# A linear-attention block on one core: 25 instead of 12 dummy matmuls at TensorE's start, and six more ahead of the first k projection

## What was changed

The dummies ahead of the first transposes go from 12 to 25 matmuls, and a call for six more stands behind the one-column matmuls, ahead of the waits of the first k projection.

```diff
             pe.wait_ge(const_done, 2)
-            keep_busy(12)
+            keep_busy(25)
 
             pe.wait_ge(ident_done, 2)
             transpose_x(0)
...
             ins.then_inc(ck_mm_done, 1)
+            keep_busy(6)
             pe.wait_ge(w_hi_done, 2)
             pe.wait_ge(w_lo_done, 2)
             project_k(0, 0)
```

## The program it belongs to

```python
# x (8, 256, 256), cond (8, 256), 16 heads of 16, all fp32
xn = layer_norm(x, norm_g, norm_b)
q = softmax((xn @ Wq + bq).reshape(B, T, H, dh), axis=-1)
k = softmax((xn @ Wk + bk).reshape(B, T, H, dh), axis=1)
v = (xn @ Wv + bv).reshape(B, T, H, dh)
ctx = einsum('bnhd,bnhl->bhdl', k, v)
y = einsum('bnhd,bhdl->bnhl', q, ctx).reshape(B, T, D)
scale, shift = split(silu(cond) @ emb_W + emb_b, 2, axis=-1)
h = layer_norm(y, sn_g, sn_b) * (1.0 + scale) + shift
return x + cond * (silu(h) @ out_W + out_b)
```

## Where the time went without the edit

| | before |
|---|---|
| time, median of 3 (lowest to highest) | 112.07 us (112.06 to 112.16) |
| the profiled execution's own span | 111.6 us |
| TensorE matmuls, busy | 95.6 us (86%) |
| VectorE, busy | 80.7 us (72%) |
| ScalarE, busy | 55.7 us (50%) |
| GpSimd, busy | 49.9 us (45%) |
| mean granted TensorE clock | 0.963 |

### Profiler output for the unedited kernel

One profiled execution on the slowest core, in us unless ns is written; L12 is line 12 of the kernel. 1 busy time (PEld: TensorE's weight loads), 2 busy tenths in 40 slices (PEclk: granted clock), 3 DMA queues, 4 the chain that ended last, 5 costly groups with the idle time before them and its releaser, 6 DMA issues.

```text
span 111.6 us, 2276 instructions
## 1 busy us (share of the span) xinstructions
PE 95.6 (86%) x734; PEld 90.6 (81%) x734; DVE 80.7 (72%) x228; ACT 55.7 (50%) x122; POOL 49.9 (45%) x72
## 2 busy tenths in 40 slices
PE   6939999999988999999999999779849679779910
PEld 6939976899977999999999998679839569669910
DVE  0476343978799699699699699669963739999720
ACT  3548091337433953953953952560282596957000
POOL 6322000351456545545545548403900751929990
PEclk9985589999999999999999999999999999999997
DMA  3999950000000000000000000000000000051455
GB/s 62 288 369 373 416 238 0 6 3 0 0 0 0 3 6 0 0 0 0 0 0 0 0 6 0 0 0 0 3 0 6 3 0 0 0 188 43 151 188 188
DMA packets 4027, 7.08 MB, mean 63 GB/s; under 512 B 433, under 2 KB 1585, under 8 KB 3890
## 3 DMA queue, kind: packets, MB, share of 16 engines
q1 hardware_dynamic: 3872, 6.95, 17.5%
q10 hardware_dynamic: 146, 0.02, 0.1%
HBM read 4.87 MB, written 2.10 MB: 62 GB/s over the span
## 4 chain that ended last, share of the span: by engine, by line
PE 52%; DVE 17%; ACT 12%; POOL 6%; issue 5%; DMA 3%; POOLq 2%; DVEq 1%; ACTq 0%
PE ps_k L196 10%; PE ps_q L196 10%; PE ps_v L196 6%; POOL x_all L805 5%; PE ps_cb L273 5%; PE ps_t L252 3%; PE ps_y L283 3%; PE ps_x L210 3%; DMA x_all<-in_x 3%; ACT h_all L695 3%; DVE kmax L426 2%; PE ps_t L292 2%; DVE kbias L434 2%; DVE yhat L491 2%; ACT s_f L712 2%
## 5 line engine op out<-in xcount | busy, mean ns | idle before, releaser
L763 POOL TENSOR_TENSOR rstd<-ve,minus_half 128x2 f32<-128x2 f32 x16 | 11.2, 702 | 53.5 <-DVE ve L408 27.9
L657 ACT ACTIVATE xhat<-x_all,nmr,rstd 128x256 f32<-128x256 f32 (+1 forms) x16 | 8.7, 594 | 11.6 <-DVE nmr L415 11.5
L805 POOL TENSOR_TENSOR x_all<-o_g,x_all 128x512 f32 x8 | 11.6, 1485 | 2.1 <-DVE o_g L528 2.1
L673 ACT ACTIVATE ek<-ps_k,kbias 128x256 f32<-128x256 f32 x16 | 7.4, 470 | 10.2 <-DVE kbias L434 10.1
L690 ACT ACTIVATE eq<-ps_x 128x512 f32<-128x512 f32 x8 | 4.8, 600 | 15.4 <-PE ps_x L261 15.4
L792 POOL TENSOR_TENSOR x_all<-x_all,gob 128x512 f32<-128x512 f32 (+1 forms) x8 | 10.5, 1317 | 1.1 <-POOL gob L790 0.8
L196 PE MATMUL ps_k<-xt_hi,wk_hi 128*128 128x256 f32 x32 | 10.2, 319 | 0.0
L196 PE MATMUL ps_v<-wv_hi,xt_hi 128*128 128x256 f32 x32 | 10.0, 314 | 0.0
L196 PE MATMUL ps_q<-wq_hi,xt_hi 128*128 128x256 f32 x32 | 9.6, 301 | 0.0
L196 PE MATMUL ps_k<-xt_lo,wk_hi 128*128 128x256 f32 x32 | 9.5, 296 | 0.0
L196 PE MATMUL ps_k<-xt_hi,wk_lo 128*128 128x256 f32 x32 | 9.5, 296 | 0.0
(11 more groups left out here) (107 smaller groups left out, 299.9 us busy)
## 6 DMA issues: line engine op xcount, KB each, us to landing
out<-x_all SPq DMA_DIRECT2D x8, 256.0 KB, 2.0
x_all<-in_x SPq DMA_DIRECT2D x1, 1536.0 KB, 9.7
gate_bc<-in_cond SPq DMA_DIRECT2D x1, 1024.0 KB, 10.8
x_all<-in_x SPq DMA_DIRECT2D x2, 256.0 KB, 4.0
emb_sb<-in_emb_W SPq DMA_DIRECT2D x1, 512.0 KB, 6.2
wk_raw<-in_Wk SPq DMA_DIRECT2D x1, 256.0 KB, 3.2
wv_raw<-in_Wv SPq DMA_DIRECT2D x1, 256.0 KB, 5.2
wq_raw<-in_Wq SPq DMA_DIRECT2D x1, 256.0 KB, 5.4
```

What stands on the lines that cost most here:

```text
L657: ins = nc.scalar.activation(xhat[:, t, :], x_all[:, i, t, :], ACT.Identity, scale=rstd1[:, t:t + 1], bias=nmr1[:, t:t + 1])
L673: nc.scalar.activation(ek[:, h, :], ps_k[:, h, :], ACT.Exp, bias=kbias[:, h:h + 1], accum_out=ksum[:, h:h + 1]).then_inc(ek_done, 1)
L763: return nc.gpsimd.tensor_tensor(rstd[:, :], ve[:, :], minus_half[:, :], ALU.pow)
L805: nc.gpsimd.tensor_tensor(x_all[:, b, :, :], o_g[:, par, :, :], x_all[:, b, :, :], ALU.add).then_inc(res_done, 1)
```

## A guess before measuring

TensorE was taken to set the pace at the start. First k begins 0.95 us late, k and v at full clock give back 2.25 us: net gain 1.3 us, forecast 110.8 us, range 110.3 to 112.0.

## Measured

Slower: a run takes 1.2% more time than it did.

The changed kernel took 112.93 us (median of four, 112.69 to 113.08). So the change is slower by 0.8 us where 1.3 us less were forecast. The ratio of the comparison on record is 1.0121, with a 95% interval of 1.0065 to 1.0177; the two medians give 1.007, and the listed times do not show where the difference comes from. Yet the traced execution is 0.3 us shorter from first to last instruction, 111.3 against 111.6 us.

What follows compares the result with a forecast made beforehand.

Steps and rivals of the forecast that it cites:

- filling the gap ahead of the transposes: TensorE's 1.89 us idle before the transposes: filled, the clock holds, k and v take about 3.0 us instead of 5.22.
- the shift made here reaches the end: From the start to 25 us waits run almost wholly through TensorE, so the net 1.3 us should reach the kernel's end.
- The named way to a slower time: Gap filled, clock still cut near 11 us in one-column stretch, v at half speed: about 113.8 us; slower 0.13 chance.
- The term that was mis-sized: Ahead of the transposes: 13 added dummies are 26 passes of 0.106 us, 2.75 us, ending near 8.3 us.
- The step that failed outright: First k and v at full clock: about 3.0 us instead of the trace's 5.22, giving back 2.25 us, net 1.3.
- the six dummies delay k by their own length less a short wait: Ahead of first k: six dummies, 12 passes, take 1.28 us; k begins near 10.75 instead of 9.79 us.

## Looking back

### Why the prediction was wrong

**The main cause of the outcome.** The 25 dummies, and the six, hold back real work that is ready. In the changed kernel the normalised x is there at 7.1 us, and its transposes begin at 9.08 us, behind 8.16 us of dummies. With 18 dummies instead of 25 and nothing else altered, the transposes began at 7.52 us and the median time fell from 112.74 to 111.74 us; with 25 and without the six it fell to 112.19 us. What the dummies buy is real but no larger: the clock no longer falls early, and the first k and v projections take 2.82 us, against 5.22 us in the first trace of the kernel before and 4.41 us in a second. The two nearly cancel in the median of all executions on one occasion (112.74 us after, 112.68 us before; in spans 111.0 against 110.5 us, and 9 of the 35 executions of before carry up to 1 us more outside the span). Against the 16 shortest of those 35 (median 111.86 us) the change loses 1.0%.

**What held.** The forecast was that filling the gap ahead of the transposes keeps TensorE at 2.4 GHz through the first k and v projections, and that these then take about 3.0 us. The granted clock is 1.00 in every window from 6 to 16 us, and they took 2.82 us. That the shift made here reaches the end held to 0.1 us up to the last stores: in eight traces of six programs (25, 18 or 12 dummies, with or without the six), from the transposes of the second x to the last piece of the chain of waits it is 92.68 to 92.77 us. The named way to a slower time, a fall of the clock near 11 us in spite of the dummies, did not happen in either trace of the changed kernel.

**The term that was mis-sized.** The prediction priced the 13 added dummies as 26 passes of 0.106 us, 2.75 us in all, so that they end near 8.3 us. The 25 dummies lasted 8.16 us instead of 4.48 us, 3.68 us more, and ended at 9.25 us. The price takes the clock's rise from the one trace of before, at 4.34 us, where 15 passes went at half speed (0.213 us apart). In the changed kernel's trace the clock rose at 5.95 us, 23 passes went at half speed, and the eight more cost 8 x (0.213 - 0.112) = 0.8 us. The price of a pass at full speed was read from eight-column passes; the dummies go at 0.112 us, which is some 0.15 us more over 26 passes. From there on the sum is 0.9 us late and otherwise nearly right: k begins at 11.67 instead of 10.75 us, and against the first trace of before the second k begins 0.27 us earlier, not 1.3.

The rise differs between executions without any change: in eight traces it lies between 4.34 and 6.95 us, with 15 to 27 slow passes ahead of it, though the first dummy starts at 1.09 us in all eight. The Trainium skill says as much in "TensorE: Matmul & The Clock Gate", Part 1: what the gate looks at runs freely and does not start with the kernel, so the number of slow matmuls varies from run to run (6, 11 or 14 in its example). The traces agree in kind and spread wider than the 500 ns either way that the Trainium skill gives there: 2.6 us from first to last.

**The step that failed outright.** The prediction took one trace, with a span of 111.6 us and 6.8 us at half speed, for the kernel, and subtracted its gain from 112.07 us. In 35 later executions the kernel before took 110.74 to 114.18 us: spans of 111.4 to 112.5 us where the mean clock was 0.962 to 0.967, 110.3 to 111.6 us at 0.972 to 0.980, and 108.9 to 109.6 us at 0.984 to 0.991. In the first trace (0.963) the clock is low from 7.8 to 14.6 us; in a second one (0.974), of the middle group, only from 9.0 to 12.4 us. So the first trace showed the longer of the two falls, and a span from the slowest group. In the later executions its span goes with times of about 113.3 us, and times of 112.0 to 112.3 us with spans of 110.3 to 110.6 us. The measured 112.07 us and the traced 111.6 us thus do not describe the same kind of start (which spans the three timed executions had is not recorded, so this is argued and not shown; a fourth, of 113.16 us, fits the traced span). The gain of the long fall was subtracted from what is by all signs the time of an execution with a shorter one. Against the first trace of before the gain is 0.3 and 0.6 us (the changed kernel's two traced spans are 111.3 and 111.0 us); against the middle group the change loses some 0.5 us (111.0 against 110.5 us of median span), and against the fastest group, with little or no early fall by its clock, nearly 2 us (111.0 against 109.1). Of the 2.1 us between the forecast 110.8 and the measured 112.93 us, the mis-sized term makes 1.0 (a traced gain of 0.3 us and not 1.3); the other 1.1 us are about what an execution like the traced one takes above 112.07 us.

**A second point.** The prediction counted that the six dummies delay k by their own length less a short wait, and took that as part of a held clock's price. Behind 25 dummies there was nothing to buy with it: without the six, k began when its operands were there, after 0.72 us of idling, the traced clock stayed up through k and v, and the mean clock of all 10 executions is 0.986 or more.

**What stays open.** Why 12 dummies are enough in some executions and not in others is read from the clock's course in two traces and from spans; no execution of before without an early fall was traced. That 112.07 us belongs to a shorter fall than the traced one is argued from spans.

### What to carry to other kernels

Dummy work that keeps a clock up should end where the data arrives: fill the wait and not more, since every pass beyond it delays the chain that the clock was to speed up. Here 18 dummies held the clock in both their traces and, by the mean clock, in 19 of 20 executions, and with the six behind them they cost 1.0 us less than 25. They too gain nothing on the shorter executions of the kernel before (ratios of 0.9996 with the six and 1.0004 without); what they take away is the long ones. Before a saving is read from a trace, see whether its span and the timed executions belong together; where the time of an unchanged kernel spreads by 3%, one trace is one draw, and a change that narrows the spread has to be judged against the whole of it.

### What the runs showed of the hardware

The course of TensorE's clock at the start is not the same from execution to execution, and most of the spread of the kernel before, 3.6 us of span (108.9 to 112.5), goes with it; at one mean clock, 0.975, the spans still differ by 0.9 us (110.5 to 111.4). In the two traces of before a later rise (5.61 against 4.34 us) goes with a later and shorter stretch at half speed (9.0 to 12.4 against 7.8 to 14.6 us), after the same idle wait cut short from 1.89 to 1.13 us by the slower dummies.

Time less span is 1.67 to 1.90 us in most executions, but 2.2 to 3.0 us in some: in 22 of 69 of the programs with 12, 12 and six, or 18 dummies, and in none of 36 of the programs with 18 and six, 25, or 25 and six. The kernel before lost it (15 of 48 executions beside the others, and the one traced again, at 113.0 us with a span of 110.3) as did two variants (three of ten each). It goes with the number of dummies and not with the clock: among the 35 executions of before it is 3 of 10 at the lowest clock, 4 of 17 in the middle and 2 of 8 at the highest.

The traces hold a likely cause, which no experiment tested. On the queue that the profile lists as q8 instruction, each trace has five transfers of 16 KB. The fifth starts at 100.6 to 102.5 us in the four traces with 24 or more dummies, and at 103.7 to 105.7 us in three of the four with fewer. In the fourth of these, the kernel before traced again, it runs from 112.2 to 113.3 us, behind the end of the span at 110.3 us, and this is the one trace known to have lost the time outside its span (2.7 us). Where it started at 105.7 us behind 18 dummies alone, it took 1.76 us, the longest of the eight; that is the trace in which the last store was waited for 2.2 us instead of 1.5.
